# Recommender tower: ids loaded a block ahead through a GpSimd copy, 13 early gathers, a first load in two parts

## The diff under test

A second buffer, `ids_in`, takes the ids from memory, and GpSimd copies it to `ids_sb` by adding a tile of zeros. The load of the next ids waits only for the copy of the ones before. The copy waits until the gathers that read `ids_sb` have landed. Ahead of the first remainders GpSimd issues 13 gathers of the second block in place of 10, so block 0 issues 3 fewer between its own remainders. The very first load of `rot` is two DMAs, of 3 and of 4 tiles; the first product needs only the 3, the second waits for the rest. In later steps it is one DMA of 7 tiles.

```diff
--- before.py
+++ after.py
@@ -69,7 +69,8 @@
 RF, RPZ, RPH, RPL, RDH, RDL = 2, 3, 3, 2, 2, 2
 COPIES = 5
 EARLY_FIELDS = 32
-AHEAD_FIELDS = 10
+FIRST_TILES = 3
+AHEAD_FIELDS = 13
 WARM = 10
 DOUBLE = 4
 GROUP = 4
@@ -139,7 +140,9 @@
         wL = sb("wL", [P, n_r, P], F32R)
         columns = sb("columns", [P, 11])
         bias, bt1, bt2, wt3 = columns[:, 0:3], columns[:, 3:7], columns[:, 7:9], columns[:, 9:11]
+        ids_in = sb("ids_in", [P, FIELDS], I32)
         ids_sb = sb("ids_sb", [P, FIELDS], I32)
+        zeros = sb("zeros", [P, FIELDS], I32)
         emb = sb("emb", [P, FIELDS, D])
         embD = sb("embD", [P, D, FIELDS])
         dense = sb("dense", [P, D])
@@ -183,6 +186,8 @@
         s_id0 = sem("s_ident_zeroed")
         s_id = sem("s_ident_ready")
         s_ids = sem("s_ids_in")
+        s_ids_copied = sem("s_ids_copied")
+        s_zeros = sem("s_zeros_ready")
         s_early = sem("s_first_fields_gathered")
         s_gather = sem("s_gathered")
         s_embD = sem("s_embD_ready")
@@ -191,6 +196,7 @@
         s_x0w = [sem(f"s_x0_written{g}") for g in range(HALVES)]
         s_dense = sem("s_dense_in")
         s_rot = sem("s_rot_in")
+        s_rot_first = sem("s_first_rot_tiles_in")
         s_rep_in = sem("s_rep_in")
         s_rep = sem("s_rep_in_psum")
         s_bcA = [sem(f"s_bcA_in{p}") for p in range(2)]
@@ -337,7 +343,7 @@
         @block.sync
         def _(sp):
             def load_ids(b):
-                sp.dma_start(ids_sb[:, :], ins["ids"][bass.ds(b * P, P), :]).then_inc(s_ids, 16)
+                sp.dma_start(ids_in[:, :], ins["ids"][bass.ds(b * P, P), :]).then_inc(s_ids, 16)
 
             def load_dense(b):
                 sp.dma_start(dense[:, :], ins["dense_ctx"][bass.ds(b * P, P), :]).then_inc(s_dense, 16)
@@ -350,8 +356,13 @@
                 for j in range(SHIFTS):
                     sp.dma_start(rep[j * FIELDS:(j + 1) * FIELDS, :],
                                  x0_rows(j, col, [[PITCH, FIELDS], [1, CHUNK]])).then_inc(s_rep_in, 16)
-                sp.dma_start(rot[:, :, :], x0_rows(1, col, [[PITCH, P], [SHIFTS * PITCH, TILES0], [1, CHUNK]])
-                             ).then_inc(s_rot, 16)
+                tiles = TILES0
+                if first(b) and k == 0:
+                    tiles = TILES0 - FIRST_TILES
+                    sp.dma_start(rot[:, :FIRST_TILES, :], x0_rows(1, col, [[PITCH, P], [SHIFTS * PITCH, FIRST_TILES],
+                                                                          [1, CHUNK]])).then_inc(s_rot_first, 16)
+                sp.dma_start(rot[:, TILES0 - tiles:, :], x0_rows(1 + SHIFTS * (TILES0 - tiles), col, [
+                    [PITCH, P], [SHIFTS * PITCH, tiles], [1, CHUNK]])).then_inc(s_rot, 16)
 
             def load_bcA(b, k):
 
@@ -390,11 +401,10 @@
             sp.dma_start(wt1d[:, :], ins["W_top1"][2 * P:2 * P + D, :]).then_inc(s_small, 16)
             sp.dma_start(wt2[:, :, :], ins["W_top2"].rearrange("(t p) n -> p t n", p=P)).then_inc(s_small, 16)
 
+            sp.wait_ge(s_ids_copied, 1)
+            load_ids(1)
             sp.wait_ge(s_trout, 1)
             write_chunk(0, 0, 0)
-            sp.wait_ge(s_early, 16 * EARLY_FIELDS)
-            sp.wait_ge(s_gather, gathered(0))
-            load_ids(1)
             sp.wait_ge(s_x0w[0], 16)
             load_rot(0, 0)
             sp.wait_ge(s_wl, 3)
@@ -423,12 +433,12 @@
                                 sp.wait_ge(s_x0w[nk // 2], written)
                             load_bcB(nb, nk, q)
                     if k == 0:
-
+                        if not last(b):
+                            sp.wait_ge(s_ids_copied, b + 2)
+                            load_ids(b + 2)
                         wait_count(sp, s_tr, 3 * b + 2)
                         load_dense(b)
                     if k == 2 and not last(b):
-                        sp.wait_ge(s_gather, gathered(b + 1))
-                        load_ids(b + 2)
                         sp.wait_ge(s_trout, 3 * b + 4)
                         write_x0(b + 1, 0)
                     if not (last(b) and k >= STEPS - 2):
@@ -456,6 +466,8 @@
 
         @block.gpsimd
         def _(pool):
+            nc.gpsimd.memset(zeros[:, :], 0).then_inc(s_zeros, 1)
+            pool.wait_ge(s_zeros, 1)
             nc.gpsimd.memset(ident[:, :], 0.0).then_inc(s_id0, 1)
             pool.wait_ge(s_id0, 1)
             nc.gpsimd.affine_select(out=ident[:, :], in_=ident[:, :], compare_op=ALU.not_equal, fill=1.0, base=0,
@@ -487,11 +499,19 @@
                 pool.wait_ge(s_half2, b + 1)
                 nc.gpsimd.tensor_tensor(zsum[:, 1, :], sum2[:, 0:P], sum2[:, P:2 * P], ALU.add).then_inc(s_z2, 1)
 
-            pool.wait_ge(s_ids, 16)
+            def copy_ids(b):
+
+                pool.wait_ge(s_ids, 16 * b + 16)
+                nc.gpsimd.tensor_tensor(ids_sb[:, :], ids_in[:, :], zeros[:, :], ALU.add).then_inc(s_ids_copied, 1)
+                pool.wait_ge(s_ids_copied, b + 1)
+
+            copy_ids(0)
             for f in range(FIELDS):
                 gather(f, s_early if f < EARLY_FIELDS else s_gather)
-            pool.wait_ge(s_ids, 32)
             pool.wait_ge(s_embD, 1)
+            pool.wait_ge(s_early, 16 * EARLY_FIELDS)
+            pool.wait_ge(s_gather, gathered(0))
+            copy_ids(1)
             for f in range(AHEAD_FIELDS):
                 gather(f)
             for seg in "01":
@@ -519,7 +539,8 @@
                 def before_gathers(slot):
 
                     if slot == EARLY_FROM and not last(b):
-                        pool.wait_ge(s_ids, 16 * b + 48)
+                        pool.wait_ge(s_gather, gathered(b + 1))
+                        copy_ids(b + 2)
                         pool.wait_ge(s_embD, b + 2)
 
                 def task(name, k):
@@ -761,7 +782,10 @@
                 b, k = st.following() if LAYER[seg] < 2 else (st.b, st.k)
                 c = b * STEPS + k
                 if seg == "0":
-                    dve.wait_ge(s_rot, 16 * c + 16)
+                    if st.steps() < 0:
+                        dve.wait_ge(s_rot_first, 16)
+                    else:
+                        dve.wait_ge(s_rot, 16 * c + 16)
                     dve.wait_ge(s_rep, c + 1)
                 elif seg == "1":
                     dve.wait_ge(s_xk1, 2 * c + 2)
@@ -774,6 +798,8 @@
                         low(st, seg, lows)
                         lows += 1
                         continue
+                    if seg == "0" and pos == 1 and st.steps() < 0:
+                        dve.wait_ge(s_rot, 16)
                     if seg == "1" and pos >= DOUBLE and pos % 2 == 0:
                         dve.wait_ge(s_bcB[(pos - DOUBLE) // 2], 16 * c + 16)
                     multiply(st, seg, pos)
```

## The program it belongs to

```python
e = jnp.stack([tbl_0[ids[:, 0]], ..., tbl_38[ids[:, 38]]], axis=1)      # 2048 x 39 x 16
x0 = xk = e
for idx, (W, b) in enumerate([(w0, b0), (w1, b1), (w2, b2)]):           # W: 39 x fk x 128
    z = relu(jnp.einsum('bhd,bkd,hks->bsd', x0, xk, W) + b[None, :, None])
    # layers 0 and 1: the first 64 maps are the next xk, the others go to the sum; layer 2: all
    ...
z = jnp.sum(jnp.concatenate(direct, axis=1), axis=-1)                   # 2048 x 256
h = jnp.concatenate([z, dense_ctx], axis=1)                             # 2048 x 272
h = jnp.maximum(h @ W_top1 + b_top1, 0.0)
h = jnp.maximum(h @ W_top2 + b_top2, 0.0)
y = h @ W_top3
```

## The kernel as it stood

| | before |
|---|---|
| median of 3 runs | 2474.1 us (2473.74 to 2474.35) |
| the profiled execution, its span | 2475.11 us, 2473.3 us |
| TensorE (PE) busy | 2387.6 us, 97% |
| VectorE (DVE) busy | 2266.7 us, 92% |
| GpSimd (POOL) busy | 2138.0 us, 86% |
| ScalarE (ACT) busy | 1460.1 us, 59% |
| mean granted TensorE clock | 0.996 |
| the 16 DMA engines (q1) | 61.5% |

### Profiler output for the unedited kernel

One profiled execution on the slowest core, in us unless ns is written; L12 is line 12 of the kernel. 1 busy time (PEld: TensorE's weight loads), 2 busy tenths in 40 slices (PEclk: granted clock), 3 DMA queues, 4 the chain that ended last, 5 costly groups with the idle time before them and its releaser, 6 DMA issues.

```text
span 2473.3 us, 32883 instructions
## 1 busy us (share of the span) xinstructions
PE 2387.6 (97%) x8972; PEld 1625.0 (66%) x8972; DVE 2266.7 (92%) x2004; ACT 1460.1 (59%) x1738; POOL 2138.0 (86%) x1379
## 2 busy tenths in 40 slices
PE   0899999999999999999999999999999999999999
PEld 0566666666666666666666666666666666666666
DVE  1799999999999989999998999999999999999996
ACT  1456565565656556565665656656565665656664
POOL 6789898889898888999888988898899889988864
PEclk9999999999999999999999999999999999999999
DMA  3856665675756756765665756756765666856751
GB/s 89 290 181 220 228 221 192 192 230 182 260 193 202 230 173 212 239 206 186 211 226 180 251 182 201 240 178 223 236 197 191 211 224 190 264 172 200 241 177 38
DMA packets 277470, 504.67 MB, mean 204 GB/s; under 512 B 24736, under 2 KB 35504, under 8 KB 277184
## 3 DMA queue, kind: packets, MB, share of 16 engines
q1 hardware_dynamic: 256960, 499.02, 61.5%
q0 software_dynamic: 20480, 5.28, 1.9%
HBM read 478.66 MB, written 25.57 MB: 204 GB/s over the span
## 4 chain that ended last, share of the span: by engine, by line
PE 89%; POOL 6%; issue 3%; DMA 1%; DVE 1%; ACT 0%; POOLq 0%; SPq 0%; ACTq 0%
PE acc L829 85%; POOL emb L466 3%; POOL loP L476 3%; PE misc L869 1%; PE misc L877 1%; PE misc L870 1%; PE misc L838 1%; PE misc L884 0%; DMA rot<-x_scratch 0%; DVE zP L744 0%; DMA x_scratch<-x0T 0%; ACT hiD L590 0%; DVE zD L748 0%; DVE loD L756 0%; DMA emb<-in_tbl,ids_sb 0%
## 5 line engine op out<-in xcount | busy, mean ns | idle before, releaser
L476 POOL TENSOR_TENSOR loP<-zP,hiP 128x1024 fp32r<-128x1024 f32 (+1 forms) x576 | 1375.5, 2399 | 132.6 <-PE acc L829 95.3
L829 PE MATMUL acc<-zF,wF 128*128 128x512 f32 (+2 forms) x1920 | 902.6, 595 | 0.0
L585 ACT ACTIVATE hiP<-zP 128x1024 fp32r<-128x1024 f32 (+1 forms) x576 | 609.5, 1058 | 347.7 <-DVE zP L744 236.0
L590 ACT ACTIVATE hiD<-zD 128x1024 fp32r<-128x1024 f32 x448 | 460.0, 1027 | 535.0 <-DVE zD L748 319.2
L466 POOL DMA_INDIRECT emb<-in_tbl,ids_sb x640 | 608.8, 951 | 177.5 <-issue 148.7
L756 DVE TENSOR_TENSOR loD<-zD,hiD 128x1024 fp32r<-128x1024 f32 x448 | 547.8, 1223 | 74.7 <-ACT hiD L590 68.9
L829 PEld LDWEIGHTS acc<-zF,wF 128*128 128x128 f32 (+2 forms) x1920 | 361.6, 190 | 285.3 <-issue 247.8
L829 PE MATMUL acc<-hiP,wL 128*128 128x512 f32 (+1 forms) x1152 | 529.7, 460 | 3.5 <-ACT hiP L585 3.5
L829 PE MATMUL acc<-hiP,wH 128*128 128x512 f32 (+1 forms) x1152 | 453.9, 394 | 0.0
L829 PE MATMUL acc<-loP,wH 128*128 128x512 f32 (+1 forms) x1152 | 407.3, 435 | 13.0 <-POOL loP L476 12.7
L829 PE MATMUL acc<-hiD,wL 128*128 128x512 f32 x896 | 405.0, 452 | 4.4 <-ACT hiD L590 4.4
(11 more groups left out here) (73 smaller groups left out, 2141.7 us busy)
## 6 DMA issues: line engine op xcount, KB each, us to landing
bcB<-x_scratch SPq DMA_DIRECT2D x192, 1024.0 KB, 5.4
bcA<-x_scratch SPq DMA_DIRECT2D x128, 1024.0 KB
rot<-x_scratch SPq DMA_DIRECT2D x64, 1792.0 KB
x_scratch<-x0T SPq DMA_DIRECT2D x64, 390.0 KB
rep<-x_scratch SPq DMA_DIRECT2D x192, 78.0 KB
emb<-in_tbl,ids_sb POOLq DMA_INDIRECT x640, 2.4
bcA<-in_w_rows SPq DMA_DIRECT2D x2, 1280.0 KB, 9.0
wt<-in_W_top SPq DMA_DIRECT2D x2, 512.0 KB, 11.1
```

The lines of the kernel that those rows point to most:

```text
L476: nc.gpsimd.tensor_tensor(loP[:rows, n % RPL, :, :], zP[:rows, n % RPZ, :, :], hiP[:rows, n % RPH, :, :].bitcast(F32), ALU.subtract).then_ ...
L585: nc.scalar.activation(hiP[:rows, n % RPH, :, :], zP[:rows, n % RPZ, :, :], ACT.Copy).then_inc(s_hiP, 1)
L590: nc.scalar.activation(hiD[:rows, n % RDH, :, :], zD[:rows, :, :], ACT.Copy).then_inc(s_hiD, 1)
L829: mm = nc.tensor.matmul(acc[:, layer, :], w, x, start=begin and t == 0, stop=end and t == len(terms) - 1)
```

## A guess before measuring

The prediction took TensorE to bound the kernel, busy in nearly all of the span once started. Its terms, 2.4 + 0.6 + 2.5 + 2.5 = 8.0 us, took 2474.1 to 2466.1 us; range 2461 to 2471 us.

## Timing with the edit

New time over old: 0.9974, so close to no change.

The changed kernel took 2467.39 us (median of 9 runs, 2464.94 to 2467.97) against 2473.98 us for the kernel before (9 runs, 2471.3 to 2474.84). The ratio is 0.9974, with a 95% interval of 0.9964 to 0.9984: faster by 6.6 us, 0.27%. The profiled executions have spans of 2466.0 and 2473.3 us, 7.3 us apart.

What follows compares the result with a forecast made beforehand.

Steps and rivals of the forecast that it cites:

- Start: TensorE's wait for the first loads: two-part load of `rot` lets its second group begin about 2.7 us sooner, net 2.4 us.
- The clock term: At the start, a shorter pause may keep TensorE's clock up: up to 1.5 us more, 0.6 us counted.
- Block 0: GpSimd has 3 gathers fewer between its remainders, 3.75 us; of TensorE's 3.8 us of waits there, 2.5 us counted.
- Later blocks: GpSimd's wait for ids, 15.9 us in 14 times, becomes a copy of about 0.35 us each; 2.5 us counted.
- the step from there to TensorE: In later blocks, GpSimd's shorter wait for ids cuts TensorE's 12.7 us of waits for GpSimd; 2.5 us counted.
- The way to slower: Copies and waits for landed gathers delay remainders TensorE needs, 0.7 us in each of 14 blocks: about 2481 us.

## Review

### Why the prediction was right, and where a step of it missed

The forecast was 2466 us, 8.0 us less than before, made of four terms. The change made the kernel 6.6 us faster in the median of 9 runs (2467.39 against 2473.98 us, ratio 0.9974 [0.9964, 0.9984]). The direction was right and the time lay within the stated range; of the four terms that for the later blocks was far too large, and that for the clock too small, so part of the agreement is luck.

**The main cause** is that TensorE gets through the first layer-0 products sooner, 3.54 us in the traces, and then gets through the rest of block 0 another 2.4 us sooner, as it waits less for GpSimd there. The parts of the change work together. With the ids route alone the kernel took 2472.7 us, with the two-part load alone 2472.2 us, and neither differs clearly from before (ratio intervals 0.9985 to 1.0005 and 0.9982 to 1.0002); with both, and still 10 gathers ahead, 2468.7 us; with the 13 gathers too, 2467.4 us. The 13 gathers without the ids route were not run. The reason is that two chains meet at the first layer-0 products. TensorE needs the first tiles of `rot` and then a remainder of GpSimd. GpSimd's first remainder started at 72.69 us before, at 72.64 us with the two-part load alone, at 72.08 us with the ids route alone, and at 68.75 us with both (71.00 us with the 13 gathers). The end of the first layer-0 products moved with it: 1.49 us sooner than before with the load alone, 0.50 us later with the route alone, 4.21 us sooner with both (3.54 us with the 13 gathers). With the load alone VectorE's first product started at 66.0 us, but the first remainder still stood behind the second ids and 10 gathers, and TensorE waited 1.89 us for it. With the ids route alone GpSimd was free, and waited 5.04 us for the high part that needs `rot`.

- **Start, forecast 3.0 us (2.4 us from the load, 0.6 us from the clock).** It was 3.54 us at the end of the first layer-0 products (79.88 to 76.34 us) and 2.97 us at TensorE's start at 109.17 us, now 106.20 us. VectorE's first product came 2.25 us sooner (2.9 us forecast for its tiles), TensorE's second group at 70.94 in place of 73.35 us, 2.4 us sooner (2.7 us forecast), the copy of the ids took 0.26 us where 0.35 us was charged, and the first two remainders ended at 75.7 us where 75.5 us was forecast. The clock term was undersized: TensorE's pause ahead of its first product shrank from 3.55 to 0.22 us and the granted clock stayed at 1.00 (2.4 GHz), where it had stood at 0.50 (1.2 GHz) from 71 to 77 us. With nothing but ten more identity products in that pause, the kernel before ended the same products 1.76 us sooner, where 0.6 us was counted. If the clock is worth as much in the changed kernel, an estimate, about 1.8 us are left for the load and GpSimd's route, where 2.4 us was forecast. The two errors nearly cancel. The Trainium skill, page "TensorE: Matmul & The Clock Gate", section "Part 1: The HAM clock gate (the "warmup" mystery)", has these two levels, the lower one after idling; the rows agree.
- **Block 0, forecast 2.5 us for 3 gathers fewer.** It was 2.4 us. From TensorE's start near 108 us to the transpose of `dense` four kernels with 10 gathers ahead took 72.70 to 72.74 us, and two with 13 took 70.31 us, with and without the two-part load. (A fifth kernel with 10, that with the two-part load alone, took 75.11 us, as its clock fell there.) The price is paid at the start: with 13 gathers the first layer-0 products end 0.67 us later than with 10, so that the three gathers net 1.7 us in the traces, and 1.3 us in the medians. The waits of TensorE for remainders in that stretch fell from 3.8 to 1.6 us.
- **Later blocks, forecast 2.5 us for the wait for ids.** This term was mis-sized: from the second weight layer of the top net in block 0 (361.00, now 355.85 us) to that of block 13 (2295.82, now 2290.11 us) only 0.56 us were won. Three more kernels with the new route of the ids won 1.11 to 1.61 us in this stretch, but one without it won 0.73 us, so what the route is worth there is not resolved; it is less than 2.5 us in each. GpSimd's wait for ids did fall, from 15.9 to 3.1 us, as forecast. But the step from there to TensorE, that its waits for GpSimd would shrink with it, failed. Beyond 350 us TensorE waited for remainders for 9.0 us before (3.4, 3.4 and 2.2 us in three stretches) and 9.4 us after (3.5, 3.7 and 2.2 us). All of the waits beyond 350 us lie in five places, some 430 us apart (near 465, 910, 1316, 1747 and 2178 us before). Ahead of the first four GpSimd's queue pauses between two gathers, for 3.29, 5.70, 5.22 and 1.80 us, and it has no other such pause of over 1 us from 100 us on; ahead of the fifth there is none. Only at the third does the wait follow at once, 3 us after the pause; at the others it comes 5 to 27 us after. So the pause accounts for the longest wait, and for the others that is not shown. The longest, before and then after:

```profile
1312.19 0.94 POOL L466 DMA_INDIRECT emb<-in_tbl,ids_sb  x1 [5.22 <-issue]
...
1315.56 0.73 PE L829 MATMUL acc<-loP,wH 128*128 128x512 f32 x2 [3.40 <-POOL loP L476]
```

```profile
1306.96 0.94 POOL L478 DMA_INDIRECT emb<-in_tbl,ids_sb  x1 [5.54 <-issue]
...
1310.32 0.73 PE L855 MATMUL acc<-loP,wH 128*128 128x512 f32 x2 [3.74 <-POOL loP L488]
```

  What makes the queue pause was not tried. The change left the pauses and the waits where they were: the time that GpSimd saved at the ids was not what TensorE waited for.
- **The end, not forecast.** The stretch from 2295.82 us to the end took 177.48 us before, and the same stretch after took 175.89 us. All of the 1.59 us lies in the last 12 entries of layer products, before and after in the chain:

```profile
2459.66 4.55 PE acc L829 x12
```

```profile
2453.89 2.97 PE acc L855 x12
```

  The granted clock was 0.72 from 2460 to 2466 us before, and 1.00 after from 2454.3 to 2460 us. Nothing of the change acts there. Of the kernels that were profiled once each, the kernel before and the changed one with `rot` in one load had the long form, and the five others the short one. So the long form comes with and without the change, and it is not counted as a gain; without it the two traces are 5.7 us apart.
- **The way to slower, copies and waits on GpSimd's own queue.** It didn't come: the copy took 0.26 us, and the remainder behind it waited 0.2 us for it. From the transpose of `dense` to the top net of block 0 the change lost 0.23 us, and the ids route alone 0.24 us.

### What to carry to other kernels

When two chains meet ahead of the first matmul, time them both up to the meeting point: shortening one of them alone brought 1 to 2 us here in the medians, not clearly more than nothing, where both together brought 5 us. An engine that issues gathers in the same queue as its arithmetic should get the gathers done while nothing can be computed; each one moved out of the busy stretch gave back 0.8 us of the 1.25 us that it takes, and cost 0.2 us at the start. A wait that is removed from an engine with slack is worth what TensorE waited for because of it, and for that the wait that TensorE has left must be traced to its own cause first.

### What the runs showed of the hardware that was not expected

The same pause of TensorE did not always cost the same. After 2.2 to 2.6 us of idling (it ended between 80 and 86 us) the granted clock fell in four of the seven profiled kernels (0.53 from 85 to 88 us in the kernel before) and not in the other three. The stretch from the second set of identity products, which fill TensorE's time behind the first layer-0 products, to the start near 108 us took 29.26 to 29.86 us in the four, and 28.47 to 28.51 us in the three, 0.8 to 1.4 us less. After a wait of 2.6 us for a remainder of GpSimd near 170 us the clock fell in one of the five kernels that had it, and the stretch to the transpose of `dense` took 75.11 in place of 72.7 us. The Trainium skill, page "TensorE: Matmul & The Clock Gate", section "Part 1: The HAM clock gate (the "warmup" mystery)", says that the number of matmuls at the lower clock varies from run to run of one kernel. The runs agree as far as their mean clock tells: in 31 runs of the unchanged kernel it was 0.994 to 0.999, and the time went with it, from 2478.41 us at 0.994 over a median of 2475.95 us in the six runs at 0.996 to 2471.49 us in the two at 0.999. No kernel was profiled twice, so which pauses make the difference was not seen. The gain of the change isn't this spread: at the same mean clock, 0.998, the median is 2473.74 us before (11 of the 31 runs) and 2467.39 us after (7 of the 9 runs). So differences of 1 to 2 us between two traces have to be read stretch by stretch, with the clock beside them, before they are put down to a change.

In the kernel before, the first 20 entries of the identity products, after 7 us of idling, took 4.18 us and the second 20 2.39 us, at a granted clock of 1.00 in the windows of both (60 to 69 us, and 79 to 82 us). Why the first are slower was not tried.
